# Feed-forward steps without plain units between them, in a fused attention and feed-forward layer

## The chip, the cores and the metric

The kernel runs on one core of a Trainium2 chip. The metric is the time of one execution on the device in microseconds, the median of several runs. The profiled execution is one more execution of the same program; times within it count from its first instruction.

## What is computed

The input `x` has 2 sequences of 1024 tokens with 256 channels. A condition of 256 channels for each sequence gives shifts, scales and gates (`sa, ca, ga, sb, cb, gb`).

```
h = layernorm(x) * (1 + ca) + sa
x = x + ga * attention(h)            # 16 heads of 16, 8 key/value heads, softmax over 1024 keys
h = layernorm(x) * (1 + cb) + sb
x = x + gb * ffn(h)

ffn(x):  gate, up = split(x @ ternary(w_gate_up).T)    # 2 x 1024 columns
         h = silu(gate) * up
         return rms_norm(h) @ ternary(w_proj).T        # 1024 -> 256
```

`ternary` replaces each group of 64 weights by -1, 0 or 1 times the mean magnitude of the group.

## The kernel before

The 2048 tokens are four blocks of 512. After a first part (weights turned, queries, keys and values projected) the attention of a block is a loop of 32 units: 4 quads of heads with 8 key tiles each. In a unit TensorE makes two pairs of score matmuls (`scores`, p = 0 and 1), ScalarE turns each pair into exponentials in one instruction of 1024 columns (`probs`), and TensorE multiplies the exponentials of two units earlier with the values (`weigh`, tile `pv`, four matmuls that the trace shows as eight rows). When a quad is complete VectorE takes it out (`take_quad`): it transposes `pv`, takes reciprocals and multiplies, and behind every second quad it transposes once more. The first `weigh` of the next quad waits for the first of these transpositions.

The rest of the layer for a block runs in the loop of the next block: while block i's attention goes on, block i-1 gets its output projection (units 2 and 3), its layer norm, and then its feed-forward in 16 steps: 8 slices of 128 hidden columns for each half of 256 tokens. A step `s` is `gate_up` (8 matmuls into the bank `gu_ps`, tile `ffn`), a tanh on ScalarE, then on VectorE `ffn_step`: the two products that make `hid` (lines 1605 and 1608) and the split of `hid` into two f16 parts (1312 and 1313). GpSimd sums the squares of `hid`. `project` for step s-1 (4 matmuls, into the half `pj_ps`) stands behind `gate_up` of step s. `gate_up` of step s+1 waits for `hid` of step s, since it overwrites the same bank; `project` waits for the split (`hid_split`). After 8 steps `leave_pj` takes the first half out of `pj_ps`, and `project` of step 8 waits for it (`pj_free`); `sum_squares` makes a half's sums on TensorE, and `finish` ends the half on VectorE in three pieces.

Each engine works its own program in order, and engines wait for each other at semaphores. The order is written by hand: the loops `turn` of TensorE, ScalarE and VectorE run over the units and look up in tables of unit numbers what else stands in a unit. A unit with no step in it is called plain here. In the kernel before steps stand in units 10 to 16, 18, 19, 21 to 24 and 26 to 28, so that 17, 20 and 25 are plain in between. The quads are taken at the start of units 1, 9, 17 and 25. In a unit of `AT_TOGETHER` both score pairs stand together ahead of the pv row, otherwise the pv row stands between them; in a unit of `AT_NEW_QUAD` the pv row stands behind `gate_up`, the second scores and `project`. Blocks 1 to 3 carry steps; block 0 has none, and block 3's own rest is done in a last part after the loops (`last_block`).

Before the loops a flag is computed that chooses between two forms of the attention; TensorE reads it from memory and branches (line 1250 and following). Ahead of that it turns the last weights (`turn_wo(1)`). `keep_warm` issues matmuls of the identity whose results nobody reads.

Of the kernel before, what the change touches and what calls it, by code (L numbers as in the profile page):

```python
# [37 lines left out]
P = 128  # L38
# [46 lines left out]
def adaln_layer(nc, x, wq, wk, wv, wo, w_gate_up, w_proj, cond, wmod, out):  # L85
# [26 lines left out]
    with ExitStack() as ctx:  # L112
        def sb(name, shape, dt=F32):
            return ctx.enter_context(nc.sbuf_tensor(name, shape, dt))
# [5 lines left out]
        ident = sb("ident", [P, P])  # L120
# [114 lines left out]
        pv_ps = ctx.enter_context(nc.psum_tensor("pv", [P, BQ], F32))  # L235
# [4 lines left out]
        xt_ps, q_ps, k_ps = scores_ps[0], scores_ps[1], pv_ps  # L240
# [5 lines left out]
        def scores_bank(i, u, p):  # L246


            if i == 0:
                return (*scores_ps, ffn_ps)[(2 * u + p + 1) % 3]  # L250
            return scores_ps[p]
# [119 lines left out]
        AT_ATTN = (9, 17, 25)  # L371
# [5 lines left out]
        FIRST_GROUPS, LAST_GROUPS = slice(0, 1024 // GROUP), slice(1024 // GROUP, 2048 // GROUP)  # L377
        AT_SCALES = (None, 5, 12)
        AT_W = (24, 26, 28, 29, 30, 31)
        AT_FFN = (10, 11, 12, 13, 14, 15, 16, 18, 19, 21, 22, 23, 24, 26, 27, 28)  # L380
        AT_NEW_QUAD = (10, 18, 26)
        AT_TOGETHER = (3, 8, 11, 12, 13, 14, 15, 16, 19, 22, 23, 24, 27, 28)
        AT_LEAVE = 20
        AT_RMS = (22, 30)
        AT_FINISH = (26, 27, 28)
        AT_LAST_PJ = 30
        REST_WEIGHTS, REST_LN2, REST_H2 = 14, 21, 4
        MOD_ATTN, MOD_REST = (0, 1), (2, 5, 3, 4)
        LAG = 2
# [270 lines left out]
        def _(act):  # L660
# [65 lines left out]
            def turn(i, ffn):  # L726
                for u in range(UNITS):
                    if not ffn and u in (0, 2):
                        act.wait_ge(split_stored[u // 2], 16 * STORES * BLOCKS // 2)
                    for p in range(2):  # L730
# [4 lines left out]
                        nc.scalar.activation(probs[:, u % RING, p], scores_bank(i, u, p)[:], ACT.Exp).then_inc(probs_made, 1)  # L735
                    if ffn and u in AT_FFN:
                        s = AT_FFN.index(u)
                        act.wait_ge(gu_made, (i - 1) * STEPS + s + 1)
# [42 lines left out]
        @block.tensor  # L781
        def _(pe):
            mm, turn_in = nc.tensor.matmul, nc.tensor.transpose
            def keep_warm(products):


                for _ in range(products):
                    mm(pv_ps[:, 0:P], ident[:], ident[:], start=True, stop=True)  # L788

            pe.wait_ge(ident_made, 1)  # L790
            keep_warm(REST_WEIGHTS)
# [36 lines left out]
            def turn_wo(b):  # L828

                pe.wait_ge(wo_scaled, (b + 1) * KC * KC)  # L830
                bank = (v_ps, xt_ps[:, 1, :])[b]
                for c in range(KC):
                    for o in range(KC):
                        ins = turn_in(bank[:, (2 * c + o) * P:(2 * c + o + 1) * P], wo_gated[:, b, o, c * P:(c + 1) * P],
                                      ident[:])
                ins.then_inc(wo_turned, 1)
# [12 lines left out]
            for i in range(BLOCKS):  # L849
# [43 lines left out]
                for t in range(QT):  # L893
                    for c in range(KC):
                        ins = mm(v_ps[:, t * P:(t + 1) * P], h_bufs[i][:, c, t * P:(t + 1) * P], wv_t[:, c, :],  # L895
                                 start=(c == 0), stop=(c == KC - 1))
# [9 lines left out]
            turn_in(qn_ps[0:1, 0:HEADS], wide[:], ident[0:HEADS, 0:HEADS]).then_inc(flag_turned, 1)  # L906
            pe.wait_ge(h_made, KC * BLOCKS)
            turn_wo(1)

            def value_tile(n, t):  # L910

# [115 lines left out]
            def sum_squares(i, half):  # L1027
                misc_start(misc_at(i, (M_RMS0, M_RMS1)[half]))
                pe.wait_ge(hid_squared, (i - 1) * STEPS + (half + 1) * HC)
                for t in range(2):  # L1030
                    ins = mm(misc_ps[:, t:t + 1], sq_sum[:, half, t * P:(t + 1) * P], ones[:, 0:1], start=True, stop=True)
                ins.then_inc(misc_made, 1)
# [35 lines left out]
            def turn(i, ffn, wide):  # L1068

                for u in range(UNITS):  # L1070
                    scores(i, u, 0, wide)
                    if ffn and u in AT_NEW_QUAD:
                        s = AT_FFN.index(u)
                        gate_up(i, s)
# [4 lines left out]
                        continue  # L1079
                    together = ffn and u in AT_TOGETHER  # L1080
                    if together:
# [5 lines left out]
                    if not together:  # L1087
                        scores(i, u, 1, wide)
                    if ffn and u in AT_FFN:
                        s = AT_FFN.index(u)  # L1090
                        gate_up(i, s)
                        project(i, s - 1)
                    if ffn:
                        if u in AT_WO:
                            project_attn(i, AT_WO.index(u))
                        if u in AT_H2:
                            turn_normed2(i, AT_H2.index(u))
                        if u == AT_LAST_PJ:
                            project(i, STEPS - 1)
                        if u in AT_RMS:  # L1100
                            sum_squares(i, AT_RMS.index(u))
                    elif u == AT_GATE:
# [158 lines left out]
        def _(dve):  # L1261
# [297 lines left out]
            def take_quad(i, g):  # L1559


                c, q = g // 2, g % 2
                dve.wait_ge(pv_used, i * UNITS + KT * (g + 1))
                v.transpose(pv_squares[:].rearrange("p s n -> p (s n)"), pv_ps[:]).then_inc(pv_copied, 1)  # L1564
                dve.wait_ge(pv_copied, i * QUADS + g + 1)
                steps.then(v.reciprocal(inv_den[:], pv_squares[:, :, HEAD_DIM:HEAD_DIM + 1]))
                steps.then(v.tensor_tensor(attn[:, c, :, q * HEAD_DIM:(q + 1) * HEAD_DIM], pv_squares[:, :, 0:HEAD_DIM],
                                           inv_den[:].to_broadcast([P, BQ // SQUARE, HEAD_DIM]), ALU.mult))
                if q:
                    v.transpose(attn_t[:, c, :], attn[:, c].rearrange("p s n -> p (s n)")).then_inc(attn_turned, 1)  # L1570
                    dve.wait_ge(attn_turned, i * KC + c + 1)
# [71 lines left out]

            def turn(i, ffn):
                for u in range(UNITS):
                    if u in AT_ATTN and u < AT_FFN[0]:
                        take_quad(i, AT_ATTN.index(u))
                    if ffn:
                        if u == AT_ATTN3:
                            take_quad(i - 1, QUADS - 1)  # L1650
                        if u in AT_WO:
                            add_attn(i, AT_WO.index(u))
                        if u == AT_LN2:
                            ln_scale(range(QT))
                            ln_rows(range(QT), lambda t: x1[:, t, :], lambda t: normed[:, t, :], normed2_made)
                            dve.wait_ge(normed2_made, i)
                        if u in AT_H2:
                            modulate2(i, AT_H2.index(u))
                    if ffn and u == AT_LEAVE:
                        leave_pj(i, 0)  # L1660
                    if ffn and u in AT_FFN:
                        ffn_step(i, AT_FFN.index(u))
                    if u in AT_ATTN and u >= AT_FFN[0]:
                        take_quad(i, AT_ATTN.index(u))
                    if ffn:
                        if u in AT_FINISH:
                            finish(i, 0, AT_FINISH.index(u))
                        if u == AT_RMS[1]:
                            leave_pj(i, 1)
                        if u == UNITS - 1 and i < BLOCKS - 1:  # L1670
                            for stage in range(3):
                                finish(i, 1, stage)
                    if ffn:
                        continue
                    for r, units in enumerate(AT_QUANTISE):
                        if u == AT_SCALES[r]:
                            scales(r)
                        for op, at in enumerate(units):
                            if u == at:
                                quantise(r, op)  # L1680
                    if u in AT_VALUES_COPY:
                        copy_values(AT_VALUES_COPY.index(u))
                    if u == AT_GATE_COPY:
                        dve.wait_ge(misc_made, FIRST_GATE + 1)
                        v.tensor_copy(ffn_gate[:].rearrange("p b n -> p (b n)"), misc_ps[:]).then_inc(misc_free, 1)
                    if u == AT_W[0] - 1:
                        bound_weights()
                    if u == AT_TOP:
                        top_weights()
                    if u == AT_BOUNDS:  # L1690
                        copy_bounds()
                    if u == AT_MAKE:
                        make_scales()
                    if u in AT_W:
                        n = AT_W.index(u)
                        dve.wait_ge(misc_made, FIRST_W[n] + 1)
                        src = misc_ps[:].bitcast(BF16)
                        if n < 4:
                            ins = v.tensor_copy(w_gu_t[:, :, n * 4 * P:(n + 1) * 4 * P],
                                                src.rearrange("p (c o) -> p c o", c=KC))  # L1700
                        else:
                            ins = v.tensor_copy(w_pr_t[:, 4 * (n - 4):4 * (n - 3), :].rearrange("p c n -> p (c n)"), src)
                        ins.then_inc(misc_free, 1)
# [92 lines left out]
```

## Time and profile before

| | |
|---|---|
| runs (median of three) | 413.2 us (408.64, 413.2, 414.71) |
| profiled execution | 407.64 us |
| its span, first to last instruction | 405.8 us |
| mean granted TensorE clock | 0.996 of full speed |
| busy: TensorE, ScalarE, VectorE, GpSimd | 384.9, 306.8, 289.0, 88.2 us |
| exponentials (ScalarE, line 735, scores) | 235 recorded, 229.1 us |
| pv matmuls (TensorE, line 968) | 1024 recorded, 136.4 us |
| chain that ended last | TensorE 76%, ScalarE 10%, VectorE 8% |

A busy TensorE has its matmuls pipelined, so the start of the next row tells how long one took better than its own duration. Where one engine is busy without a hole, the time of the stretch is the sum of its work; where it has holes, the engine named as the releaser was late. The tiles are named by the memory that they lie in, so `w_neg` and `w_pos` stand for feed-forward tiles that reuse the weights' buffers.

### The profile page before, as it was taken

To read this page: it belongs to the slowest core of one execution; us is meant where nothing else is said; L and a number is where in the kernel's file an instruction comes from. 1 tells how busy PE (TensorE), PEld (TensorE's weight loads), DVE (VectorE), ACT (ScalarE), POOL (GpSimd) and SP (SyncE) were. 2 spreads that over 40 slices of the span, in tenths; PEclk is the share of its full clock that TensorE was granted. 3 is DMA by queue.
4 is the path that set the end of the run, shared out by engine and by line. 5 is a ranking of instruction groups with operands and counts; after the bars stand their busy time and mean duration, and the time that the engine had idled before them with its cause. 6 is when DMAs were issued, how large, how long until landed. Compare 5 with 4: busy or idle time off the path is not lost.

```text
span 405.8 us, 7335 instructions
## 1 busy us (share of the span) xinstructions
PE 384.9 (95%) x2746; PEld 168.3 (41%) x2746; DVE 289.0 (71%) x687; ACT 306.8 (76%) x377; POOL 88.2 (22%) x128
## 2 busy tenths in 40 slices
PE   7999899999999999999999999999999999999993
PEld 7663433222333344443323444433334434347462
DVE  4979899968545767668566676676657656768995
ACT  2446499999888888888889788789698887841660
POOL 3044000000000043344100442432004425320330
PEclk9999999999999999999999999999999999999998
DMA  7944990000000202020300000002000000000001
GB/s 247 358 160 140 284 256 29 0 21 22 0 21 0 60 1 61 2 59 2 111 0 22 0 22 0 21 2 72 2 0 2 0 2 2 2 26 2 26 3 55
DMA packets 17799, 21.23 MB, mean 52 GB/s; under 512 B 2016, under 2 KB 15072, under 8 KB 17760
## 3 DMA queue, kind: packets, MB, share of 16 engines
q1 hardware_dynamic: 16480, 18.62, 15.3%
q0 software_dynamic: 480, 1.57, 1.1%
q10 hardware_dynamic: 800, 0.53, 0.4%
q8 instruction: 24, 0.39, 0.4%
q14 instruction: 15, 0.12, 0.1%
HBM read 13.90 MB, written 6.82 MB: 51 GB/s over the span
## 4 chain that ended last, share of the span: by engine, by line
PE 76%; ACT 10%; DVE 8%; issue 4%; DMA 2%; SPq 0%; DVEq 0%; ACTq 0%
PE pv L968 25%; PE scores L953 13%; PE ffn L1008 12%; ACT probs L735 9%; PE ffn L1022 6%; PE scores L867 4%; PE scores L1164 2%; PE pv L867 2%; DMA w_gu_t<-in_L_attn_wv_dram 2%; PE misc L985 1%; PE ffn L985 1%; PE misc L916 1%; PE ffn L895 1%; PE ffn L953 1%; PE scores L825 1%
## 5 line engine op out<-in xcount | busy, mean ns | idle before, releaser
L735 ACT ACTIVATE probs<-scores 128x1024 f32<-128x1024 f32 x235 | 229.1, 1033 | 35.1 <-PE scores L953 34.6
L968 PE MATMUL pv<-probs,v_all 128*32 128x512 f32 x1024 | 136.4, 604 | 1.1 <-DVE pv_squares L1564 0.8
L953 PE MATMUL scores<-q_wide_op,k_wide_op 48*128 48x512 f16 x470 | 81.5, 384 | 5.8 <-ACT probs L735 3.5
L953 PEld LDWEIGHTS scores<-q_wide_op,k_wide_op 48*128 48x128 f16 x470 | 19.7, 93 | 91.2 <-ACT probs L735 61.0
L1605 DVE SCALAR_TENSOR_TENSOR w_neg<-w_pos,ffn 128x256 f32<-128x256 f32 x48 | 20.2, 421 | 45.8 <-ACT w_pos L739 45.6
L1008 PE MATMUL ffn<-w_stage,w_gu_t 128*128 128x256 f16 x384 | 50.2, 274 | 1.4 <-DVE w_stage L1313 0.8
L1008 PEld LDWEIGHTS ffn<-w_stage,w_gu_t 128*128 128x128 bf16 x384 | 33.7, 98 | 38.0 <-issue 33.0
L632 POOL TENSOR_TENSOR w_neg<-w_pos 128x256 f32<-128x256 f32 x42 | 27.4, 653 | 85.1 <-DVE w_pos L1608 85.1
L629 POOL TENSOR_TENSOR w_neg<-w_pos 128x256 f32<-128x256 f32 x6 | 4.0, 668 | 157.9 <-DVE w_pos L1608 105.2
L968 PEld LDWEIGHTS pv<-probs,v_all 128*32 128x32 f32 x1024 | 20.3, 107 | 39.7 <-issue 33.3
L1313 DVE TENSOR_TENSOR w_neg<-w_pos,w_neg 128x256 f16<-128x256 f32 x48 | 34.4, 716 | 1.6
L633 POOL TENSOR_TENSOR w_neg<-w_neg 128x256 f32<-128x256 f32 x42 | 33.1, 787 | 3.3
L1022 PE MATMUL ffn<-w_pr_t,w_neg 128*128 128x256 bf16 x192 | 29.0, 274 | 0.0
L739 ACT ACTIVATE w_pos<-ffn,tanh_scale 128x256 f32<-128x256 f32 x48 | 22.9, 476 | 7.6 <-PE ffn L1008 7.6
L1608 DVE SCALAR_TENSOR_TENSOR w_pos<-w_neg,hid_scale,ffn 128x256 f32<-128x256 f32 x48 | 23.1, 481 | 1.7
L735 ACT ACTIVATE probs<-ffn 128x1024 f32<-128x1024 f32 x21 | 22.5, 1070 | 0.6 <-PE ffn L953 0.5
L1564 DVE STREAM_TRANSPOSE pv_squares<-pv 128x512 f32<-128x512 f32 x16 | 11.4, 712 | 13.1 <-PE pv L968 13.0
L1022 PEld LDWEIGHTS ffn<-w_pr_t,w_neg 128*128 128x128 f16 x192 | 16.9, 98 | 6.2 <-issue 2.0
L1164 PE MATMUL scores<-w_stage,w_gu_t 128*128 128x512 f16 x64 | 15.2, 380 | 1.0 <-DVE probs L1746 0.9
L1312 DVE CAST w_neg<-w_pos 128x256 f16<-128x256 f32 x48 | 14.1, 293 | 1.7
L788 PE MATMUL pv<-ident 128*128 128x128 f32 x78 | 11.8, 322 | 1.6 <-POOL ident L572 1.6
L707 ACT ACTIVATE probs<-scores 128x512 f16<-128x512 f32 x8 | 4.8, 597 | 10.0 <-PE scores L867 10.0
(234 smaller groups left out, 435.6 us busy)
## 6 DMA issues: line engine op xcount, KB each, us to landing
q_wide_op<-q_scratch SPq DMA_DIRECT2D x32, 96.0 KB, 2.3
k_wide_op<-k_scratch SPq DMA_DIRECT2D x16, 192.0 KB, 3.6
x_sb<-_attn_hidden_states_dram SPq DMA_DIRECT2D x4, 512.0 KB, 8.5
w_stage<-in_L_ffn_w_gate_up_dram SPq DMA_DIRECT2D x2, 1024.0 KB, 13.3
q_scratch<-probs SPq DMA_DIRECT2D x8, 256.0 KB, 3.3
out_dram<-w_stage POOLq DMA_DIRECT2D x6, 256.0 KB, 2.7
w_bf<-in_L_wmod_dram SPq DMA_DIRECT2D x1, 1024.0 KB, 9.1
q_scratch<-probs SPq DMA_DIRECT2D x8, 128.0 KB, 3.4
```

The lines of the kernel that those rows point to most:

```text
L632: steps.then(nc.gpsimd.tensor_tensor(hid_sq, hid[:, s % 2, :], hid[:, s % 2, :], ALU.mult))
L633: nc.gpsimd.tensor_tensor(sq_sum[:, half, :], sq_sum[:, half, :], hid_sq, ALU.add).then_inc(hid_squared, 1)
L735: nc.scalar.activation(probs[:, u % RING, p], scores_bank(i, u, p)[:], ACT.Exp).then_inc(probs_made, 1)
L739: nc.scalar.activation(tanh_g[:, s % 2, :], gu_ps[:, 0, :], ACT.Tanh, scale=tanh_scale[:]).then_inc(tanh_made, 1)
L867: ins = mm(dst, lhs, h_bufs[i][:, c, :], start=(c == 0), stop=(c == KC - 1))
L953: ins = mm(scores_bank(i, u, p)[:, e, :], k_op[rows, 2 * g + p, kt * P:(kt + 1) * P], q_op[rows, i % 2, 2 * g + p, :], start=True, stop=True)
L968: ins = mm(pv_ps[32 * h:32 * h + 32, :], v_all[:, i // 2, g, kt, h // 2, :], probs[:, u % RING, h // 2, h % 2, :], start=(kt == 0), stop=( ...
L1008: ins = mm(gu_ps[:, gu, :], w_gu_t[:, c, gu * H + hc * P:gu * H + (hc + 1) * P], h2[:, c, part, half * HALF:(half + 1) * HALF], start=(c = ...
L1022: ins = mm(pj_ps[:, t, :], hid_parts[:, s % 2, part, t * P:(t + 1) * P], w_pr_t[:, hc, :], start=(hc == 0 and part == 0 and t == 0), stop= ...
L1164: ins = mm(scores_ps[s % 2][:, gu, :], w_gu_t[:, c, gu * H + s * P:gu * H + (s + 1) * P], h2[:, c, part, :], start=((c, part) == first), s ...
L1313: v.tensor_tensor(parts[1], src, parts[0], ALU.subtract).then_inc(signal, 1)
L1608: v.scalar_tensor_tensor(hid[:, k, :], silu_g, hid_scale[:], gu_ps[:, 1, :], ALU.mult, ALU.mult).then_inc(hid_made, 1)
```

## The change

All sixteen steps stand in units 10 to 25, one in each, and the plain units 17, 20 and 25 become units 26 to 28. `AT_NEW_QUAD` keeps unit 10 alone, and all other units with a step have their scores together. On VectorE a quad is taken ahead of the step of its unit. The last `project` moves from unit 30 to 27, the second `sum_squares` with the second `leave_pj` from 30 to 29, the first `leave_pj` from 20 to 19. Five matmuls of the identity are added ahead of the reading of the flag, into a bank that is free then.

```diff
-        AT_FFN = (10, 11, 12, 13, 14, 15, 16, 18, 19, 21, 22, 23, 24, 26, 27, 28)
-        AT_NEW_QUAD = (10, 18, 26)
-        AT_TOGETHER = (3, 8, 11, 12, 13, 14, 15, 16, 19, 22, 23, 24, 27, 28)
-        AT_LEAVE = 20
-        AT_RMS = (22, 30)
+        AT_FFN = (10, 11, 12, 13, 14, 15, 16, 17, 18, 19, 20, 21, 22, 23, 24, 25)
+        AT_NEW_QUAD = (10,)
+        AT_TOGETHER = (3, 8, *AT_FFN[1:])
+        AT_LEAVE = 19
+        AT_RMS = (22, 29)
         AT_FINISH = (26, 27, 28)
-        AT_LAST_PJ = 30
+        AT_LAST_PJ = 27
+        REST_FLAG = 5
...
-            def keep_warm(products):
+            def keep_warm(products, bank=pv_ps[:, 0:P]):
                 for _ in range(products):
-                    mm(pv_ps[:, 0:P], ident[:], ident[:], start=True, stop=True)
+                    mm(bank, ident[:], ident[:], start=True, stop=True)
...
             turn_wo(1)
+            keep_warm(REST_FLAG, xt_ps[:, 0, 0:P])
...
                 for u in range(UNITS):
-                    if u in AT_ATTN and u < AT_FFN[0]:
+                    if u in AT_ATTN:
                         take_quad(i, AT_ATTN.index(u))
...
                     if ffn and u in AT_FFN:
                         ffn_step(i, AT_FFN.index(u))
-                    if u in AT_ATTN and u >= AT_FFN[0]:
-                        take_quad(i, AT_ATTN.index(u))
```

In the changed kernel the lines of the loops stand two lower, so L955 is the old L953. TensorE in block 1, units 17 and 18, before: scores 953, pv 968, `gate_up` 1008, `project` 1022.

```order
L953 MATMUL scores<-q_wide_op,k_wide_op 128x512 x2
L968 MATMUL pv<-probs,v_all 32x512 x4
L953 MATMUL scores<-q_wide_op,k_wide_op 128x512 x4
L1008 MATMUL ffn<-w_stage,w_gu_t 128x256 x8
L953 MATMUL scores<-q_wide_op,k_wide_op 128x512 x2
L1022 MATMUL ffn<-w_pr_t,w_neg 128x256 x4
L968 MATMUL pv<-probs,v_all 32x512 x4
```

The same two units in the changed kernel, without the `project` that ends unit 18.

```order
L955 MATMUL scores<-q_wide_op,k_wide_op 128x512 x4
L970 MATMUL pv<-probs,v_all 32x512 x4
L1010 MATMUL ffn<-w_stage,w_gu_t 128x256 x8
L1024 MATMUL ffn<-w_pr_t,w_neg 128x256 x4
L955 MATMUL scores<-q_wide_op,k_wide_op 128x512 x4
L970 MATMUL pv<-probs,v_all 32x512 x4
L1010 MATMUL ffn<-w_stage,w_gu_t 128x256 x8
```

Between step 7's `gate_up` and the one of step 8 there are now one `project`, two score pairs and one pv row. On VectorE the four rows of the quad stand between step 6 and step 7 in both kernels, and `leave_pj` between step 8 and step 9.

VectorE in block 1 from the end of step 12 on, before: the end of the quad at unit 25, step 13, then the first piece of `finish` (1630).

```order
L1567 TENSOR_TENSOR attn<-pv_squares,inv_den 128x16x16
L1605 SCALAR_TENSOR_TENSOR w_neg<-w_pos,ffn 128x256
L1608 SCALAR_TENSOR_TENSOR w_pos<-w_neg,hid_scale,ffn 128x256
L1312 CAST w_neg<-w_pos 128x256
L1313 TENSOR_TENSOR w_neg<-w_pos,w_neg 128x256
L1630 TENSOR_SCALAR var_eps<-misc,rms_eps 128x2
L1267 TENSOR_SCALAR rms<-var_eps 128x2
L1270 SCALAR_TENSOR_TENSOR rsq_tmp<-rms 128x2
L1271 TENSOR_TENSOR rsq_tmp<-rsq_tmp,var_eps 128x2
L1272 SCALAR_TENSOR_TENSOR rms<-rsq_tmp,rms 128x2
L1605 SCALAR_TENSOR_TENSOR w_neg<-w_pos,ffn 128x256
```

The same place in the changed kernel, where the quad of unit 25 stands behind step 14 and ahead of step 15.

```order
L1569 TENSOR_TENSOR attn<-pv_squares,inv_den 128x16x16
L1607 SCALAR_TENSOR_TENSOR w_neg<-w_pos,ffn 128x256
L1610 SCALAR_TENSOR_TENSOR w_pos<-w_neg,hid_scale,ffn 128x256
L1314 CAST w_neg<-w_pos 128x256
L1315 TENSOR_TENSOR w_neg<-w_pos,w_neg 128x256
L1632 TENSOR_SCALAR var_eps<-misc,rms_eps 128x2
L1269 TENSOR_SCALAR rms<-var_eps 128x2
L1272 SCALAR_TENSOR_TENSOR rsq_tmp<-rms 128x2
L1273 TENSOR_TENSOR rsq_tmp<-rsq_tmp,var_eps 128x2
L1274 SCALAR_TENSOR_TENSOR rms<-rsq_tmp,rms 128x2
L1278 TENSOR_TENSOR rsq_tmp<-rms 128x2
```

The pieces of `finish` follow one another now, where before each of them stood between two steps.

TensorE around the flag, before, from `turn_wo(1)` to the first scores.

```order
L834 MATMUL scores<-ident,attn 128x128 x4
L1250 TENSOR_LOAD flag
L1250 ISA x2
L1250 COMPARE_AND_BRANCH
L953 MATMUL scores<-q_wide_op,k_wide_op 128x512 x2
```

The same in the changed kernel.

```order
L835 MATMUL scores<-ident,attn 128x128 x4
L789 MATMUL scores<-ident 128x128 x5
L1252 TENSOR_LOAD flag
L1252 ISA x2
L1252 COMPARE_AND_BRANCH
L955 MATMUL scores<-q_wide_op,k_wide_op 128x512 x2
```

The five added matmuls stand behind the transpositions and ahead of the load of the flag.

## Rows read from the trace of the kernel before

**Rows 1.** Length, busy us: PE, PEld, DVE, ACT, POOL; granted clock, DMA.

```profile
142.00:154.00 12.00, 12.00 (x100) 5.45 (x96) 7.71 (x17) 9.65 (x12) 5.75 (x8) 1.00 0.12 30
```

**Rows 2.** Order of time, unit 14 of block 1: start, us, engine.

```profile
147.68 0.61 PE L953 MATMUL scores<-q_wide_op,k_wide_op 48*128 48x512 f16 x4
...
148.22 1.06 PE L968 MATMUL pv<-probs,v_all 128*32 128x512 f32 x8
...
149.22 1.05 PE L1008 MATMUL ffn<-w_stage,w_gu_t 128*128 128x256 f16 x8
...
150.10 0.60 PE L1022 MATMUL ffn<-w_pr_t,w_neg 128*128 128x256 bf16 x4
...
150.30 0.47 ACT L739 ACTIVATE w_pos<-ffn,tanh_scale 128x256 f32<-128x256 f32 x1 [0.19 <-PE ffn L1008]
...
150.63 0.61 PE L953 MATMUL scores<-q_wide_op,k_wide_op 48*128 48x512 f16 x4
...
150.81 0.42 DVE L1605 SCALAR_TENSOR_TENSOR w_neg<-w_pos,ffn 128x256 f32<-128x256 f32 x1 [0.94 <-ACT w_pos L739]
```

**Rows 3.** Order of time, ScalarE alone, block 1.

```profile
175.67 1.94 ACT L735 ACTIVATE probs<-scores 128x1024 f32<-128x1024 f32 x2 [0.35 <-PE scores L953]
...
179.88 2.85 ACT L735 ACTIVATE probs<-scores 128x1024 f32<-128x1024 f32 x3 [0.23 <-PE scores L953]
...
194.89 6.83 ACT L735 ACTIVATE probs<-scores 128x1024 f32<-128x1024 f32 x7 [0.23 <-PE scores L953]
```

**Rows 4.** Order of time, all engines, block 1, from unit 17 on.

```profile
156.53 0.39 PE L953 MATMUL scores<-q_wide_op,k_wide_op 48*128 48x512 f16 x2
...
156.71 0.42 DVE L1605 SCALAR_TENSOR_TENSOR w_neg<-w_pos,ffn 128x256 f32<-128x256 f32 x1 [0.94 <-ACT w_pos L739]
...
157.17 0.48 DVE L1608 SCALAR_TENSOR_TENSOR w_pos<-w_neg,hid_scale,ffn 128x256 f32<-128x256 f32 x1
...
158.01 0.71 DVE L1313 TENSOR_TENSOR w_neg<-w_pos,w_neg 128x256 f16<-128x256 f32 x1
...
158.65 0.70 DVE L1564 STREAM_TRANSPOSE pv_squares<-pv 128x512 f32<-128x512 f32 x1
...
160.13 0.71 DVE L1570 STREAM_TRANSPOSE attn_t<-attn 128x512 f32<-128x512 f32 x1
...
166.33 0.68 DVE L1618 TENSOR_TENSOR w_stage<-ffn,ffn_gate 128x512 f32<-128x512 f32 x1
```

**Rows 5.** Order of time, TensorE alone, block 1.

```profile
171.79 0.51 PE L1031 MATMUL misc<-ones,w_neg 128*128 128x1 f32 x4
...
172.23 0.60 PE L953 MATMUL scores<-q_wide_op,k_wide_op 48*128 48x512 f16 x4
...
178.13 0.39 PE L953 MATMUL scores<-q_wide_op,k_wide_op 48*128 48x512 f16 x2
...
187.51 1.03 PE L1008 MATMUL ffn<-w_stage,w_gu_t 128*128 128x256 f16 x8
...
189.04 0.39 PE L953 MATMUL scores<-q_wide_op,k_wide_op 48*128 48x512 f16 x2
```

**Rows 6.** Order of time, VectorE alone, block 1.

```profile
186.88 0.48 DVE L1608 SCALAR_TENSOR_TENSOR w_pos<-w_neg,hid_scale,ffn 128x256 f32<-128x256 f32 x1
```

**Rows 7.** Order of time around the flag, all engines.

```profile
48.68 0.66 PE L834 MATMUL scores<-ident,attn 128*128 128x128 f32 x4
...
50.76 0.39 PE L953 MATMUL scores<-q_wide_op,k_wide_op 48*128 48x512 f16 x2 [1.43 <-DVE probs L1373]
...
51.30 0.18 DVE L1476 TENSOR_SCALAR w_scale<-w_sum 128x32 bf16<-128x32 f32 x1 [1.55 <-issue]
```

**Rows 8.** Last 6 us, columns as in rows 1.

```profile
400.00:406.00 6.00, 0.00 (x0) 0.00 (x0) 2.37 (x6) 0.00 (x0) 0.00 (x0) 0.74 0.27 90
```

**Rows 9.** The chain that ended last, block 0: start, us, what.

```profile
108.96 0.99 PE pv L968 x8
...
111.16 0.99 PE pv L968 x8
```

## The prediction

> **What bounds the kernel now.** I read the busy time by stretch first, then the order of time inside the three blocks that carry feed-forward steps. In the stretch where steps follow one another TensorE is busy 12.00 of 12 us at a granted clock of 1.00, and no other engine is above 9.65 [rows 1]. One unit with a step is visible as a repeating group [rows 2]: four score matmuls from 147.68 to 148.22 (0.54 us), the eight pv rows to 149.22 (1.00), gate and up to 150.10 (0.88), the projection of the step before to 150.63 (0.53). That is 2.95 us of TensorE without a hole. ScalarE's tanh starts 1.08 after gate and up starts, and VectorE's first operation of the step 0.51 after that. A plain unit lacks 1.41 us of this. When TensorE has no gap a plain unit costs its own matmuls; when several plain units stand together ScalarE's two exponentials set the pace: one more exponential in a run takes 0.91 us (2.85 for three against 1.94 for two), or 0.978 in the run that begins at 194.89 (6.83 for seven) [rows 3], so 1.82 to 1.96 for a unit. So the block has a TensorE stage (units 10 to 28) and a ScalarE stage (29 to 31 and on into the next block). The change redraws this line; the block comes three times, so each 0.1 us in it is 0.3 us.
>
> **Part 1, the three plain units leave the run.** All times here count from the start of unit 17, 156.53 in block 1 [rows 4]. Before, units 17 to 28 hold nine steps and three plain units and end when unit 29 starts, at 189.04 [rows 5], that is 32.51. The second exponential of unit 31, which opens the run of seven at 194.89 [rows 3], is at 38.36. I follow the changed order to the same exponential, first with no new wait: nine units of 2.95 and one sum of squares of 0.44 (171.79 to 172.23) [rows 5] make 26.99. Unit 26 is then plain. In before a plain unit after a step starts at 178.13 [rows 5] and its second exponential at 179.88 [rows 3], 1.75 later; ten exponentials later comes the one looked for. At 0.91 to 0.978 each that is 26.99 + 1.75 + 9.1 to 9.78 = 37.84 to 38.52 against 38.36: between 0.5 us gained and 0.2 lost in a block. The little that is gained is in the units 18 and 26, whose scores no longer stand apart, and in the hole of unit 28; what the plain units give up is that they no longer lie under TensorE's work but set the pace themselves.
>
> **Part 2, the quad ahead of step 7.** On VectorE nothing changes place here; on TensorE the plain unit that gave the quad its time is gone. Step 6 ends on VectorE at 158.01 + 0.71 = 158.72, the quad starts at 158.65 and its last transposition ends at 160.13 + 0.71 = 160.84 [rows 4], which is 4.31 from the start of unit 17. In the changed order the pv row that the quad waits for ends at 1.54, so the quad neither starts earlier nor later. But gate and up of step 7 now run at 1.54, with no plain unit ahead of them; tanh comes at 2.62 and step 7 could start on VectorE at 3.13. The queue is in order, so it starts at 4.35, after the quad: 1.22 late. From the first operation of a step to the end of `hid` are 0.46 + 0.48 (156.71, 157.17) [rows 4], so `hid` is there at 5.29. What is queued behind it: gate and up of step 8 may not overwrite their bank before. The start after such a wait is 0.15 later, as 186.88 + 0.48 = 187.36 [rows 6] and the matmul at 187.51 [rows 5] show, so 5.44. TensorE has been ready since 2.95 + 1.54 = 4.49: 0.95 idle. The projection of step 7 wants its split, 1.30 + 0.71 = 2.01 after the first operation (156.71 to 158.72), 6.36, and with 0.15 it starts at 6.51 instead of 6.32. Unit 18 ends at 7.04 and lasts 4.09 instead of 2.95: **1.14 us**.
>
> **Part 3, `leave_pj` ahead of step 9 without a plain unit.** The projection of step 8 opens the accumulator anew and so waits for `leave_pj`, 0.68 us long (166.33) [rows 4], which stands behind step 8 on VectorE. Step 8: gate and up at 5.44, first operation 1.59 later at 7.03, end at 9.04; `leave_pj` follows 0.07 before that end, as the quad does behind step 6 above, and ends at 9.65. TensorE's projection is ready at 7.04 + 2.42 = 9.46 and starts at 9.80: **0.34 us**. After that the step's loop (1.59 + 0.94 + 0.15 = 2.68) fits in 2.95, and nothing is late any more. The quad at unit 25 holds up step 15 alone; no gate and up stands behind it, and its projection now waits until unit 27, so I cost it at nothing; the cover is the plain unit 26. The rest of `finish` and the second `leave_pj` move into plain units, where VectorE has nothing else to do.
>
> **The block's sum.** 1.14 + 0.34 = 1.48 on top of 37.84 to 38.52 gives 39.32 to 40.00: 0.96 to 1.64 us longer than before, 1.3 in the middle, **3.9 us for three blocks** (2.9 to 4.9). If a wait releases without the 0.15, a block loses some 0.3 less, so 2.0 at the lowest.
>
> **Part 4, the five filler matmuls before the flag.** Four such transpositions take 0.66 us (48.68 to 49.34) [rows 7], so five take about 0.8. The next matmul starts at 50.76 after an idle time of 1.43 [rows 7], which is the flag's reading and the branch, and no clock was lost there: 1.00 around it. If the flag's reading goes on while the filler runs, it lies inside the 1.43 and costs 0; if the reading starts only when the array is done, it costs 0.8, once. Not below nothing in this execution, since the clock is full already. I take 0: VectorE, which reads the same flag, comes out of it 1.55 after its last operation, whose end it had to wait for [rows 7]; TensorE needs 1.43, which is less, so its reading began before its last transposition was done. 0.8 stays in the range. The Trainium skill, "TensorE: Matmul & The Clock Gate", section "Part 2: What happens when you issue a matmul", says that the sequencer takes the next instruction as soon as one is handed to the array and doesn't wait for its end; by that the sum is without the 0.8, and no run here shows it yet.
>
> **The level.** The profiled execution took 407.64 us (span 405.8 and 1.8 around it); the runs took 408.64, 413.2 and 414.71. By the profile the sum is 407.64 + 3.9 = 411.5. The profile lies at the low end of the four; the middle of the four is 410.9, so I forecast **414.8**. About 2% (8 us) is what a measurement of this kernel tells from no change.
>
> **Rivals.** *No stall:* VectorE is idle for nearly 1 us in each step's unit, and if the quad overlaps what I take to wait, parts 2 and 3 fall away: -1.6 to +0.5 for three blocks, 409.3 to 411.4. For it speaks the idle time; against it that it lies before tanh, not behind the quad. Chance 0.12. *The filler cures the clock:* in the profile the granted clock falls only after the last matmul (0.74 in the last 6 us, with TensorE at 0.00) [rows 8]. If in the two slower runs it fell to 1.2 GHz in the 1.43 us hole or behind it, the filler takes that away and all runs come to the lowest level: 408.6 + 3.9 = 412.5. For it speaks the spread of 6 us in the runs, against it that the profile has the hole and keeps 1.00. The Trainium skill, same page, "Part 1: The HAM clock gate", says that the slow clock is the state of rest and only activity lifts it; this hole at 1.00 neither confirms nor denies it. Chance 0.20. *The plain stretch drags:* scores for the second pair stand behind a whole pv row on TensorE, and if ScalarE waits for them in each unit, the six plain units go at the 2.20 us of 108.96 to 111.16 [rows 9]: unit 31's exponential is then at 28.47 + 1.75 + 11.0 = 41.22, 2.86 late, 8.6 in all, 419.5. It passes 2% from a pace of 2.18. Against it stand 1.82 and 1.96 [rows 3], measured with the same two banks. Chance 0.10, and it is the slow end.
>
> **How the numbers follow.** The forecast has 0.58. Range: down to 407.5 (no stall: 407.64 less 1.6, plus half of the 3.3 between the profile and the middle of the four), up to 420.5 (the dragging stretch with 0.8 for the filler). Faster by over 2% needs the first two rivals together and more: 0.03. Slower by over 2% is the third: 0.09. Within 2%: 0.88.
>
> **What would show it.** TensorE idle 0.95 ahead of gate and up in unit 18 with VectorE's `hid` as the releaser, and 0.2 and 0.34 ahead of two projections, in each of three blocks; no idle time in units 20 to 25; ScalarE without a break from the second exponential of unit 26; a hole before the first scores shorter by 0.8 with the same start. I am wrong if gate and up of step 8 follow their pv row at once, if the six plain units take more than 2.1 us each, or if the first scores move by more than 0.3.

## The result, and the profile after

The changed kernel takes 411.83 us (median of 20 runs, 410.77 to 415.38), the kernel before 408.75 (20 runs, 407.01 to 414.77): 1.0083 times as long, 95% interval 1.0057 to 1.0108, so 2.3 to 4.4 us more. The ratios here and below leave out executions more than 1.5% above the fastest of their kernel, so they are not the quotients of the medians. The profiled execution took 414.52 us with a span of 412.8, which is 7.0 longer than the span before. The trace tells where these 7.0 are. First the blocks: TensorE alone, the output projection of the first half at unit 2 of blocks 1 and 2, in the kernel before.

```profile
118.34 1.99 PE L985 MATMUL misc<-wo_g,attn_t 128*128 128x256 f32 x8
...
200.67 1.99 PE L985 MATMUL misc<-wo_g,attn_t 128*128 128x256 f32 x8
```

The same two rows of the changed kernel.

```profile
121.10 1.99 PE L987 MATMUL misc<-wo_g,attn_t 128*128 128x256 f32 x8
...
204.67 1.99 PE L987 MATMUL misc<-wo_g,attn_t 128*128 128x256 f32 x8
```

A block takes 83.57 us instead of 82.33, 1.24 more, and so does the next one (204.67 to 288.24 against 200.67 to 283.00). Three blocks make 3.7 us: the first row behind them, the projection at the start of the last part, starts at 368.11 instead of 361.63, which is 6.48 or 2.76 and 3 times 1.24 later. The first of the two rows shown is already 2.76 later; that comes from before the blocks and is looked at below.

Inside a block, TensorE alone in the changed kernel, block 1, units 17 to 19 and the start of unit 26 (the rows that answer to [rows 2, 4, 5]).

```profile
159.29 0.61 PE L955 MATMUL scores<-q_wide_op,k_wide_op 48*128 48x512 f16 x4
...
162.25 0.61 PE L955 MATMUL scores<-q_wide_op,k_wide_op 48*128 48x512 f16 x4
162.78 1.06 PE L970 MATMUL pv<-probs,v_all 128*32 128x512 f32 x8
164.72 1.03 PE L1010 MATMUL ffn<-w_stage,w_gu_t 128*128 128x256 f16 x8 [0.88 <-DVE w_pos L1610]
165.71 0.61 PE L1024 MATMUL ffn<-w_pr_t,w_neg 128*128 128x256 bf16 x4
166.26 0.60 PE L955 MATMUL scores<-q_wide_op,k_wide_op 48*128 48x512 f16 x4
...
167.79 1.05 PE L1010 MATMUL ffn<-w_stage,w_gu_t 128*128 128x256 f16 x8
168.98 0.61 PE L1024 MATMUL ffn<-w_pr_t,w_neg 128*128 128x256 bf16 x4
169.52 0.60 PE L955 MATMUL scores<-q_wide_op,k_wide_op 48*128 48x512 f16 x4
...
187.56 0.39 PE L955 MATMUL scores<-q_wide_op,k_wide_op 48*128 48x512 f16 x2
```

The starts of the scores give the units: unit 17 lasts 2.96, unit 18 4.01 (162.25 to 166.26), unit 19 3.26 (to 169.52), and units 20 to 25 take 18.04 together, five of 2.95 and the one with the squares 3.29. The bracket at 164.72 names VectorE's `hid` as what ended 0.88 us of idle time; from the end of the pv row by starts (162.78 + 1.00) the wait is 0.94. The page of the changed kernel, over all three blocks, has 2.6 us of idle time ahead of `gate_up` that `hid` ended, three times 0.88:

```profile
L1010 PE MATMUL ffn<-w_stage,w_gu_t 128*128 128x256 f16 x384 | 50.2, 274 | 3.7 <-DVE w_pos L1610 2.6
```

The same stretch on VectorE:

```profile
160.77 0.72 DVE L1315 TENSOR_TENSOR w_neg<-w_pos,w_neg 128x256 f16<-128x256 f32 x1
161.41 0.70 DVE L1566 STREAM_TRANSPOSE pv_squares<-pv 128x512 f32<-128x512 f32 x1
...
162.89 0.71 DVE L1572 STREAM_TRANSPOSE attn_t<-attn 128x512 f32<-128x512 f32 x1
163.64 0.42 DVE L1607 SCALAR_TENSOR_TENSOR w_neg<-w_pos,ffn 128x256 f32<-128x256 f32 x1
164.10 0.48 DVE L1610 SCALAR_TENSOR_TENSOR w_pos<-w_neg,hid_scale,ffn 128x256 f32<-128x256 f32 x1
...
168.24 0.68 DVE L1620 TENSOR_TENSOR w_stage<-ffn,ffn_gate 128x512 f32<-128x512 f32 x1
```

Step 7 starts right behind the quad at 163.64, with no idle time ahead of it; the tanh that it needs had ended on ScalarE at 162.38 (161.91 + 0.47). The projection of step 8 starts at 168.98, just behind `leave_pj` (168.24 + 0.68). The plain units at the end, ScalarE alone:

```profile
189.31 7.52 ACT L736 ACTIVATE probs<-scores 128x1024 f32<-128x1024 f32 x8 [0.23 <-PE scores L955]
197.06 8.66 ACT L736 ACTIVATE probs<-scores 128x1024 f32<-128x1024 f32 x9 [0.23 <-PE scores L955]
```

From the second exponential of unit 26 on there is one short break of 0.23; eight exponentials in 7.52 us are 0.94 each, 1.88 for a unit. The clock in the head, by stretch, with the columns of [rows 1]:

```profile
8.00:10.00 2.00, 1.43 (x14) 1.27 (x12) 1.76 (x10) 1.17 (x3) 0.00 (x0) 1.00 1.11 399
10.00:12.00 2.00, 2.00 (x15) 2.00 (x15) 1.39 (x6) 0.09 (x1) 0.00 (x0) 0.70 0.99 387
...
14.00:16.00 2.00, 2.00 (x4) 0.82 (x3) 1.78 (x9) 0.00 (x0) 0.00 (x0) 0.50 1.09 349
...
18.00:20.00 2.00, 2.00 (x14) 1.48 (x13) 1.79 (x5) 0.50 (x2) 0.00 (x0) 1.00 1.10 347
```

From 10.8 to 17.6 us this execution ran at 1.2 GHz (0.50), where the profiled execution before kept 2.4. The turning of the flag, the last transposition ahead of it (`ffn<-ident,wide`), is 2.76 us later for it (51.34 against 48.58). It is in a part that the change doesn't touch. So 2.76 and 3.7 of the 7.0 are accounted for; the last half microsecond is in the tail, behind the row at 368.11, where the last projections ran at 0.50.

### The profile page after: what moved, and what is told of

Same layout as the page of the kernel before. It is cut to its first block, busy times and chain, and to the rows that moved or that the text cites. A ratio compares the mean times of both kernels' runs of the same rounds, so it can differ in the third digit from the quotient of the medians.

```text
span 412.8 us, 7355 instructions
## 1 busy us (share of the span) xinstructions
PE 391.1 (95%) x2756; PEld 172.5 (42%) x2756; DVE 286.6 (69%) x687; ACT 307.0 (74%) x377; POOL 88.3 (21%) x128
## 4 chain that ended last, share of the span: by engine, by line
PE 67%; ACT 13%; DVE 12%; issue 5%; DMA 2%; SPq 0%; DVEq 0%; ACTq 0%
PE pv L970 20%; ACT probs L736 12%; PE scores L955 10%; PE ffn L1010 10%; PE scores L868 4%; PE ffn L1024 4%; PE scores L1166 2%; PE pv L868 2%; DMA w_gu_t<-in_L_attn_wv_dram 2%; PE misc L987 1%; PE ffn L987 1%; PE misc L918 1%; DVE w_pos L1610 1%; DVE w_neg L1315 1%; PE ffn L896 1%
## 5 line engine op out<-in xcount | busy, mean ns | idle before, releaser
L955 PE MATMUL scores<-q_wide_op,k_wide_op 48*128 48x512 f16 x470 | 80.9, 384 | 5.8 <-ACT probs L736 4.4
L955 PEld LDWEIGHTS scores<-q_wide_op,k_wide_op 48*128 48x128 f16 x470 | 19.0, 93 | 84.3 <-ACT probs L736 59.7
L1024 PEld LDWEIGHTS ffn<-w_pr_t,w_neg 128*128 128x128 f16 x192 | 17.8, 98 | 5.2 <-DVE w_neg L1315 1.4
```

The costliest lines, as they stand in the source:

```text
L955: ins = mm(scores_bank(i, u, p)[:, e, :], k_op[rows, 2 * g + p, kt * P:(kt + 1) * P], q_op[rows, i % 2, 2 * g + p, :], start=True, stop=True)
L1024: ins = mm(pj_ps[:, t, :], hid_parts[:, s % 2, part, t * P:(t + 1) * P], w_pr_t[:, hc, :], start=(hc == 0 and part == 0 and t == 0), stop= ...
```

## The experiments

Each line gives the median, the ratio to the kernel before run beside it, and the spacing of the two rows above. The spacing holds no start and no end; the medians do, and executions of one kernel lie up to some 8 us apart there (407.0 to 414.8 for the kernel before), so I read the mechanism from the spacing. The kernels were run in three series, each beside the kernel before; the changed kernel has a series of its own, above.

| kernel | median us (lowest to highest) | ratio, 95% interval | block us |
|---|---|---|---|
| before, as run beside the kernels below | 410.4 to 411.2 (407.0 to 414.8) | 1 | 82.33 |
| changed | 411.83 (410.77 to 415.38) | 1.0083 (1.0057 to 1.0108) | 83.57 |
| e1 quad split | 410.30 (408.90 to 411.66) | 0.9991 (0.9952 to 1.0030) | 82.71 |
| e2 plain unit 19 | 415.55 (413.44 to 417.08) | 1.0101 (1.0037 to 1.0165) | 84.37 |
| e3 filler alone | 408.51 (407.48 to 410.84) | 0.9992 (0.9959 to 1.0025) | 82.34 |
| e4 plain units at 19, 22, 26 | 415.06 (414.41 to 416.54) | 1.0101 (1.0041 to 1.0161) | 84.21 |
| e5 the same, scores apart behind them | 409.17 (406.73 to 410.31) | 0.9952 (0.9919 to 0.9985) | 82.20 |
| e6 before, head and flag filled | 408.62 (408.10 to 409.45) | 0.9962 (0.9932 to 0.9992) | 82.34 |
| e7 changed, no filler | 413.93 (410.94 to 416.53) | 1.0099 (1.0057 to 1.0140) | 83.58 |
| e8 quad split, projection later | 408.50 (407.33 to 411.72) | 0.9983 (0.9941 to 1.0025) | 82.40 |
| e9 e5 with the head's holes filled | 407.31 (406.90 to 408.64) | 0.9924 (0.9887 to 0.9961) | 82.20 |
| e10 e5 with the whole head filled | 408.59 (407.81 to 409.81) | 0.9949 (0.9910 to 0.9987) | 82.20 |

**e1: is it the quad?** Only the first transposition stays ahead of step 7. The diffs here are shortened, with `...` for what is left out; here `take_quad` has been given the parts that it is to do.

```diff
...
-                        take_quad(i, AT_ATTN.index(u))
+                        take_quad(i, AT_ATTN.index(u), (0,) if ffn and u in (17,) else (0, 1, 2))
...
                         ffn_step(i, AT_FFN.index(u))
+                    if ffn and u in (17,):
+                        take_quad(i, AT_ATTN.index(u), (1,))
+                    if ffn and u == 20:
+                        take_quad(i, 1, (2,))
```

> The changed kernel, but at unit 17 only the first transposition of the quad stands ahead of step 7; its reciprocals and product stand behind step 7 and its second transposition behind step 10. If the quad ahead of the step is the cost: no idle time ahead of gate and up of step 8 (0.9 us before), the wait for leave_pj grows from 0.3 to about 0.5, a block loses 0.85 against the changed kernel, and the time is 1.002 to 1.003 of the kernel before. If the cost is that plain units stand together and ScalarE sets their pace: still 1.007 or more.

A block takes 0.86 less than in the changed kernel, as expected of the first theory. All engines of this kernel in order of time, TensorE's part, units 18 and 19:

```profile
160.92 0.61 PE L955 MATMUL scores<-q_wide_op,k_wide_op 48*128 48x512 f16 x4
...
161.46 1.06 PE L970 MATMUL pv<-probs,v_all 128*32 128x512 f32 x8
...
162.46 1.05 PE L1010 MATMUL ffn<-w_stage,w_gu_t 128*128 128x256 f16 x8
...
165.41 1.05 PE L1010 MATMUL ffn<-w_stage,w_gu_t 128*128 128x256 f16 x8
...
166.78 0.61 PE L1024 MATMUL ffn<-w_pr_t,w_neg 128*128 128x256 bf16 x4 [0.33 <-DVE w_stage L1622]
```

Gate and up of step 8 follows its pv row at once (161.46 + 1.00), so the 0.88 is gone. What is left is the wait for `leave_pj` ahead of the projection of step 8: 0.33 in the bracket, and 0.49 by starts (165.41 + 0.88 to 166.78), the measure by which it was 0.31 in the changed kernel. So it grew to the expected 0.5. That the plain units together are the whole loss is refuted: they still stand together here.

**e8: is the rest `leave_pj`?** On top of e1 the projection of step 8 stands one unit later, without adding work (`HC` is the number of slices, 8).

```diff
                         gate_up(i, s)
-                        project(i, s - 1)
+                        if s == HC + 2:
+                            project(i, s - 2)
+                        if s != HC + 1:
+                            project(i, s - 1)
```

> The kernel with the split quad, and the projection of step 8 stands one unit later, ahead of that of step 9, so that leave_pj has a unit's time. If part 3 is right: the 0.33 us that TensorE waits for leave_pj are gone and a block takes 82.3 to 82.4 us, as in the kernel before, although the six plain units stand together: 1.000. If the plain units together cost something of their own: 82.7 as with the split quad alone.

TensorE alone, units 19 and 20 of block 1:

```profile
164.99 1.05 PE L1010 MATMUL ffn<-w_stage,w_gu_t 128*128 128x256 f16 x8
165.97 0.61 PE L955 MATMUL scores<-q_wide_op,k_wide_op 48*128 48x512 f16 x4
...
167.72 1.03 PE L1010 MATMUL ffn<-w_stage,w_gu_t 128*128 128x256 f16 x8
168.59 1.04 PE L1024 MATMUL ffn<-w_pr_t,w_neg 128*128 128x256 bf16 x8
```

Unit 19 goes from gate and up straight to the next scores, and the two projections stand together at 168.59. A block takes 82.40, 0.07 more than before. So taking away the two waits on VectorE gives back 1.17 of the 1.24 us, while six plain units still stand in a row. The new order has a wait of its own: gate and up of step 10 starts at 167.72, 0.22 later than behind its pv row (166.50 + 1.00), since unit 19 without its projection lasts 2.52 (163.45 to 165.97) and the loop of a step, from gate and up to gate and up, 2.73 (164.99 to 167.72). So six plain units in a row, with what the changed order saves elsewhere, cost next to nothing.

**e2: plain unit 19 for `leave_pj`.**

```diff
-        AT_FFN = (10, 11, 12, 13, 14, 15, 16, 17, 18, 19, 20, 21, 22, 23, 24, 25)
+        AT_FFN = (10, 11, 12, 13, 14, 15, 16, 17, 18, 20, 21, 22, 23, 24, 25, 26)
...
-        AT_LAST_PJ = 27
+        AT_LAST_PJ = 28
```

> The changed kernel, but unit 19, where leave_pj stands, is plain again and the steps end at unit 26. If parts 2 and 3 are right: the wait of 0.3 ahead of the projection of step 8 is gone, the wait of 0.9 ahead of gate and up of step 8 stays, and the quad of unit 25 now delays step 14 by some 0.25, since a gate and up stands behind it; 1.006 to 1.007 of the kernel before. If the three plain units together are the cost: a third of 0.008 comes back, and the two waits don't matter.

Both theories missed the time of a block, which is 0.80 longer than in the changed kernel. TensorE alone, the two rows with idle time in units 18 to 20 of block 1:

```profile
163.58 1.03 PE L1010 MATMUL ffn<-w_stage,w_gu_t 128*128 128x256 f16 x8 [0.88 <-DVE w_pos L1610]
167.94 0.39 PE L955 MATMUL scores<-q_wide_op,k_wide_op 48*128 48x512 f16 x2 [0.87 <-ACT probs L736]
```

The wait of 0.88 stays and the one for `leave_pj` is gone, as expected, and the gate and up behind step 14 is 0.20 late (expected 0.25). But a new wait of 0.87 stands behind the plain unit: its second score pair comes late, behind a pv row, and the next unit, an `AT_TOGETHER` one, wants that pair's bank back ahead of its own pv row.

**e4 and e5: plain units between steps, but where?** e4 puts them at 19, 22 and 26, splits both quads and takes all scores of units with a step together, but for unit 10.

```diff
-        AT_FFN = (10, 11, 12, 13, 14, 15, 16, 17, 18, 19, 20, 21, 22, 23, 24, 25)
+        AT_FFN = (10, 11, 12, 13, 14, 15, 16, 17, 18, 20, 21, 23, 24, 25, 27, 28)
...
-        AT_RMS = (22, 29)
-        AT_FINISH = (26, 27, 28)
-        AT_LAST_PJ = 27
+        AT_RMS = (22, 30)
+        AT_FINISH = (26, 29, 30)
+        AT_LAST_PJ = 30
...
-                        take_quad(i, AT_ATTN.index(u))
+                        take_quad(i, AT_ATTN.index(u), (0,) if ffn and u in (17, 25) else (0, 1, 2))
...
+                    if ffn and u in (17, 25):
+                        take_quad(i, AT_ATTN.index(u), (1,))
+                    if ffn and u == 20:
+                        take_quad(i, 1, (2,))
```

> A version that should beat both: plain units at 19 (leave_pj), 22 and 26, steps in 10 to 18, 20, 21, 23 to 25, 27, 28, all scores of step units together except in unit 10, the quads of units 17 and 25 split so that only the first transposition stands ahead of the step, the pieces of the first finish in units 26, 29 and 30. If TensorE's work with no hole sets the time of units 10 to 28: 0.75 us less in a block than before, 2.2 in all, 0.995. If plain units cost the same wherever they stand and the order of scores matters nothing: 1.000.

It was meant to beat both, and a block takes 1.88 more than in the kernel before. TensorE in unit 20, in order of time with the other engines:

```profile
168.18 0.39 PE L955 MATMUL scores<-q_wide_op,k_wide_op 48*128 48x512 f16 x2 [0.87 <-ACT probs L736]
```

This is the row that e2 has, and now there are three plain units ahead of a unit with its scores together; the three waits in block 1 are 0.87, 0.26 and 0.87. e5 changes the three units behind them alone; the diff is against e4.

```diff
-        AT_TOGETHER = (3, 8, *AT_FFN[1:])
+        AT_TOGETHER = (3, 8, 11, 12, 13, 14, 15, 16, 17, 18, 21, 24, 25, 28)
```

> The kernel with plain units at 19, 22 and 26, but in the units behind them, 20, 23 and 27, the pv row stands between the two score pairs again. If that kernel lost its time because scores taken together behind a plain unit wait 0.9 us for ScalarE's second exponential: the three waits in a block are gone, a block takes 81.9 to 82.2 us (82.33 in the kernel before, 84.21 there), 0.997 to 1.000 of the kernel before. If the split quads or the places of leave_pj and finish were the cost: still 84, 1.010.

TensorE alone in units 19 and 20:

```profile
165.95 1.06 PE L970 MATMUL pv<-probs,v_all 128*32 128x512 f32 x8
166.95 0.39 PE L955 MATMUL scores<-q_wide_op,k_wide_op 48*128 48x512 f16 x2
167.27 1.05 PE L1010 MATMUL ffn<-w_stage,w_gu_t 128*128 128x256 f16 x8
```

With the pv row ahead of the second pair there is no idle time, and a block takes 82.20: 0.13 less than before and 2.01 less than e4. The kernel before has its scores apart in unit 21 and its special order in 18 and 26, all behind plain units, where this wait would come.

**e3 and e7: what does the filler do?** The filler is the five added matmuls ahead of the flag. e3 is the kernel before with the filler and nothing else; e7 is the changed kernel without it.

```diff
             turn_wo(1)
+            keep_warm(5, xt_ps[:, 0, 0:P])
```

> The kernel before with nothing but the five filler matmuls ahead of the flag. If the flag's reading goes on while they run: 1.000, the first scores 2.2 us after the turning of the flag as before, and slower executions as often as before, with the clock low elsewhere than at the flag. If the reading waits for them: 0.8 us more, 1.002. If the filler keeps the clock up: the executions above 411 us are gone.

```diff
-        REST_FLAG = 5
+        REST_FLAG = 0
```

> The changed kernel without its five filler matmuls. If the filler only fills: the same as the changed kernel, 1.008, as often slow as that. If the filler keeps the clock up at the flag: half of the executions 4 to 6 us above the lowest ones, as with the kernel before, and the lowest ones where the changed kernel has its own, 411.

TensorE around the flag with the filler (e3), from the turning of the flag to the first scores:

```profile
49.62 0.17 PE L906 MATMUL ffn<-ident,wide 16*1 16x16 f32 x1
...
50.21 1.28 PE L788 MATMUL scores<-ident 128*128 128x128 f32 x10
51.96 0.39 PE L954 MATMUL scores<-q_wide_op,k_wide_op 48*128 48x512 f16 x2 [0.47 <-issue]
```

The same rows of the changed kernel:

```profile
51.34 0.17 PE L907 MATMUL ffn<-ident,wide 16*1 16x16 f32 x1
...
51.93 1.28 PE L789 MATMUL scores<-ident 128*128 128x128 f32 x10
53.52 0.39 PE L955 MATMUL scores<-q_wide_op,k_wide_op 48*128 48x512 f16 x2 [0.31 <-issue]
```

In e3 the first scores come 2.34 us after the turning of the flag; they come 2.18 after it in the kernel before (48.58 to 50.76, [rows 7]) and 2.18 in the changed kernel (51.34 to 53.52). So the filler costs at most 0.2. But e3's executions end within 3.4 us of each other, all below 411, while 12 of the 23 of the kernel before beside it lie above 411. Its ratio is 0.9992, so the filler takes away long executions and doesn't shorten the short ones. Without it (e7), the first scores and the stretches behind them:

```profile
52.39 0.39 PE L955 MATMUL scores<-q_wide_op,k_wide_op 48*128 48x512 f16 x2 [1.44 <-issue]
```

```profile
52.00:54.00 2.00, 1.59 (x12) 0.76 (x12) 0.98 (x4) 1.10 (x2) 0.00 (x0) 0.99 0.96 327
54.00:56.00 2.00, 2.00 (x8) 1.11 (x8) 1.97 (x2) 2.00 (x3) 0.00 (x0) 0.50 0.87 208
56.00:58.00 2.00, 2.00 (x12) 0.30 (x10) 1.97 (x3) 1.59 (x2) 0.00 (x0) 0.66 1.11 199
58.00:60.00 2.00, 2.00 (x16) 0.77 (x14) 1.51 (x1) 1.81 (x2) 0.00 (x0) 1.00 1.11 225
```

Behind the hole of 1.44 us, which ends at 52.39, the clock falls to 1.2 GHz, from 54.0 to 57.4. From the turning of the flag to the first output projection it is 71.27 us here (50.20 to 121.47) and 69.76 in the changed kernel: 1.5 us lost. Nine of its twelve executions lie above 413, and six of the twenty of the changed kernel in its own series do. No long execution of the kernel before has a trace, but each has its mean granted clock: 0.976 to 0.987 in the twelve above 411 beside e3, 0.989 to 0.997 in the other eleven. So the long ones have more of the low clock; that it lies behind the flag in them is likely and not shown.

**e6, e9 and e10: the low clock in the head.** e6 adds more such matmuls to e3: four while the weights are awaited, one behind each product of two columns, four behind the first turning of x. e9 and e10 are e5 with the same; e9 leaves out those between the products.

```diff
             ins.then_inc(w_turned, 1)
+            keep_warm(4)
             pe.wait_ge(wkv_in, 32)
...
                 modulation(MOD_ATTN, k_ps, at)
+                keep_warm(1, flat_pj[:, 0:P])
             turn_x(0)
+            keep_warm(4, flat_pj[:, 0:P])
```

> The kernel before with the five filler matmuls ahead of the flag, and in the first 13 us eight more in holes of TensorE and one behind each of the four products of two columns. If the low clock between 10 and 18 us that most of the profiles show comes from the little that TensorE does there: the clock stays at 1.00 in the head, blocks take 82.33 as before, and the executions end within 2 us of each other at 406 to 408, 0.995 to 0.999 of the kernel before. If the low clock comes whatever TensorE does: 3 to 7 us of it as with the filler alone, and some 0.6 us more for the added matmuls on the path.

> The kernel whose block was the shortest (plain units at 19, 22, 26, scores apart behind them), with eight filler matmuls in the two holes of the head, none between the products of two columns. If the holes make the clock fall: 1.00 in the head, nothing added to the path, 405.5 to 407.5. If the products of two columns do: the low clock stays as it was, 407 to 410 as without these fillers.

> The same kernel with the eight fillers in the holes and one behind each of the four products of two columns, as in the kernel before with a filled head. Blocks of 82.20 and a head without low clock: 0.4 us below that one, all executions within 2 us of each other at 408, 0.994 to 0.996 of the kernel before. If the two changes don't add: 408.6 or more.

The head of e9, by stretch:

```profile
10.00:12.00 2.00, 2.00 (x20) 2.00 (x20) 1.62 (x8) 0.41 (x2) 0.00 (x0) 1.00 1.02 402
...
14.00:16.00 2.00, 2.00 (x9) 1.18 (x8) 1.79 (x9) 1.08 (x2) 0.00 (x0) 1.00 1.10 351
```

The clock stays at 1.00 in the head of all three profiles, one for each kernel, where every profile without these fillers, but that of the kernel before, has 3 to 7 us at 0.50. The fillers between the products are not needed for that in e9's profile and cost time: the first output projection is at 118.47 in e9 and 119.67 in e10. They are the likely reason why e6, with all its executions within 1.4 us, ends at 408.62 and not between 406 and 408. e9 has the lowest median: 407.31 us, 0.9924 of the kernel before (0.9887 to 0.9961), and its executions lie within 1.7 us. Its interval overlaps that of e5. e10, expected 0.4 below e6, has 408.59 against 408.62, so the medians don't show that the two changes add.

## Why the prediction was right, and where it was not

*The sum of the block* was 1.3 us (0.96 to 1.64); the spacing gives 1.24. *Part 2*, the quad ahead of step 7, was 1.14: unit 18 is 1.06 longer, with a wait of 0.94 by starts for the predicted 0.95 and 0.11 ahead of the projection for 0.19. *Part 3*, `leave_pj`, was 0.34: unit 19 is 0.31 longer. e1 and e8 take the two away one after the other, and the block goes from 83.57 to 82.71 to 82.40. *Part 1*, the plain units together with no new wait, was to lie between 0.5 us gained and 0.2 lost; 1.24 less the 1.06 and 0.31 of the two units leaves 0.13 gained. *Part 4*, the filler at no cost, is right for the changed kernel: the way from the flag to the first scores is 2.18 us with it and without (2.34 in e3). The filler itself was mis-sized: the four transpositions that gave its price are four rows, the five matmuls are ten, which fill some 1.1 us and leave 0.31 of the hole, not 0.6. So the flag's reading goes on while the array works. The Trainium skill, "TensorE: Matmul & The Clock Gate", "Part 2: What happens when you issue a matmul", says that the sequencer takes the next instruction without waiting for the one in the array to end; the trace agrees, with 2.18 on both sides. By the letter the last sign of being wrong came: the first scores are 2.76 later. Counted from the flag they haven't moved; the 2.76 are the low clock in the head, which the prediction didn't reckon with. The ends of the range don't come out of their own terms: they would be 407.7 and 420.3.

*The level* is the step that failed, and with it the forecast of 414.8 was 3.0 us too high. I took 410.9, the middle of four executions, for the kernel before, and put the sum on it unchanged. But the added matmuls move the level: in one series e3 has a median of 408.51 beside 411.18 for the kernel before. With e3's level the sum is 408.51 + 3.7 = 412.2, and 411.83 was measured. I gave the case that the filler changes the level only 0.20; e3 shows that it does, e7's trace and counts point the same way, and the time of that case, 412.5, is the nearest to the one measured. It came in part only: six of the twenty executions of the changed kernel still lie above 413, and the one of them that was profiled has its low clock in the head.

That the difference of the medians, 3.1, is near the forecast 3.9 is partly luck. The median of the kernel before depends on how many long executions a series has: it is 408.75 in the series of the changed kernel, which makes up 2.15 of the 3.0, and 410.4 to 411.2 in the three others, near the 410.9. Beside one of those the same 411.83 would be 0.6 to 1.5 us more, an estimate, and not 3.1.

Of the other rivals, *no stall* is refuted by the bracket of 0.88, and *the dragging stretch* by ScalarE's run of eight in 7.52 us, 1.88 for a unit and not 2.20. The plain units that the change takes out of the run were VectorE's time for the quad and for `leave_pj`; what it wins in holes and in scores taken together is about what the plain units lose at the end (0.13 more by the units above, 0.07 less by e8), so the two waits remain.

## What to carry to other kernels

A unit with nothing in it can be another engine's time: before taking it out, list what VectorE does in it, and who waits for the operation behind. A long chain that is moved ahead of a critical step can be cut: the one piece that somebody waits for ahead of it, the others behind it (e1 gets 0.86 of 1.24 back with that). And a level that moves by up to 8 us between executions is worth a look of its own at the granted clock: e9, with eight matmuls whose results nobody reads, has its median 1.9 us below that of e5, run in another series, and its first output projection 1.5 earlier (118.47 against 119.96), while the better order of e5 saves 0.4 in its three blocks.

## What was not expected of the hardware

The clock falls behind a hole of 1.44 us in one execution (e7) and not behind one of 1.43 in another [rows 7]. It also falls where TensorE has no hole of that size: in the changed kernel's profile the low stretch begins at 10.8 us, with one hole of 0.57 in the 9 us ahead of it, 1.6 us into products of two columns (9.23 to 11.04), in which the engine counts as busy all the time. In e9 it falls in the tail, at 396.3 us, in a run of 24 rows of products of one column, with one hole of 0.31 in the 15 us ahead of it. Whether the holes or these products matter is not shown: e9's head has the same products of two columns, with its holes filled, and stays at 1.00. The Trainium skill, "TensorE: Matmul & The Clock Gate", "Part 1: The HAM clock gate", says that activity lifts the clock and rest lets it fall; the runs agree in that the three profiles with the two holes of the head filled (e6, e9, e10) have 1.00 there, and eight of the nine others have a low stretch.
